# Half of a gather replaced by a table lookup, and part of the dense layers moved behind the sums loop

## The diff under test

- Of the four `dinv` gathers of each edge chunk two stay. For the other two tiles the degree of `src` is looked up as that of `dst` is, four chunks ahead (`LS = 2`, `AHEAD = 4`), and its root taken in the same chain; a second `place` computes rows and columns for the sources.
- The one-hot codes, made by VectorE, become step codes made by ScalarE (`Sign`), against a table of differences (`steps`) that TensorE makes once.
- The first 31 dense chunks run as before; of the last 18 only the first layernorm and its store do, with a second store to `x1m`. Their layers run in `dense_late`, after the sums loop.
- In the sums loop the lookups get two sets of three PSUM banks; `ps_w` and `ps_ag` have one bank each instead of two, `fsum` has three buffers instead of two.
- The dense loops are unrolled in full. GpSimd no longer takes part in the start of the messages loop; it waits for the stores of `out` before its first scatter of results.

```diff
+LS = 2
+LW = (TPC + LS) * P
+AHEAD = 4
+NOW = CH - 18
...
+    def early(self):
+
+        return 0 <= self.n < NOW
+
+    def late(self):
+
+        return NOW <= self.n < CH
...
+        x1m = nc.dram_tensor("x1m", (N, D), F32).ap()
...
-        ps_w = [ps[0:D, s, :] for s in range(2)]
-        ps_ag = [ps[:, 3 + s, 0:EF] for s in range(2)]
-        look_bank = lambda s, t: (5, 6, 7, 2)[2 * s + t // 2]
-        ps_look = [[ps[:, look_bank(s, t), (t % 2) * LC:(t % 2 + 1) * LC] for t in range(TPC)] for s in range(2)]
+        ps_w = ps[0:D, 0, :]
+        ps_ag = ps[:, 3, 0:EF]
+        look_bank = lambda s, t: (5, 6, 4, 7, 2, 1)[3 * s + t // 2]
+        ps_look = [[ps[:, look_bank(s, t), (t % 2) * LC:(t % 2 + 1) * LC] for t in range(TPC + LS)] for s in range(2)]
...
 # ScalarE, dense
+                if n.late():
+                    dst_ap, parts = x_chunk(n.n, x1m)
+                    act.dma_start(dst_ap, x_in[0:parts, n.slot, :]).then_inc(d_st1m[n.slot], 16)
...
 # ScalarE, sums
+                if c.n < CH:
+                    act.wait_ge(q_row[c.slot], rows_landed(c))
+                    if c.n + AHEAD >= 2:
+                        act.wait_ge(q_look, c.n + AHEAD - 1)
...
+                    for i in range(LQ):
+                        ins = act.activation(l_hot[c.slot][:, i, looked(c)], l_row[:, c.slot, looked(c)], ACT.Sign,
+                                             bias=step_r[:, i:i + 1])
+                    ins.then_inc(q_hot, 1)
...
 # TensorE, sums
+            def look(b, tiles):
+
+                for t in tiles:
+                    for g in range(LQ):
+                        for a in range(2):
+                            mm = pe.matmul(ps_look[b.slot][t], l_hot[b.slot][:, g, t * P:(t + 1) * P], steps[:, g, a, :],
+                                           start=g == 0 and a == 0, stop=g == LQ - 1 and a == 1)
+                return mm
...
                 if b.real():
                     pe.wait_ge(q_w, b.n + 1)
-                    if b.after(2):
-                        pe.wait_ge(q_f, b.n - 1)
+                    if b.n >= 1:
+                        pe.wait_ge(q_f, b.n)
...
+                    look(b, range(0 if b.real() else TPC, TPC + LS if b.back(-AHEAD).real() else TPC)).then_inc(q_look, 1)
                 if d.real():
                     pe.wait_ge(q_f, d.n + 1)
-                    if d.after(2):
-                        pe.wait_ge(q_v, 6 * (d.n - 1))
+                    if d.n >= 1:
+                        pe.wait_ge(q_v, 6 * (d.n - 1) + 5)
...
+            each_chunk(sums_pass, 2, 3, -AHEAD)
+            pe.sem_inc(m_start, 1)
+            pe.wait_ge(m_start, 3)
+
+            def dense_late(c):
+                b = c.back(2)
+                if c.late():
+                    pe.wait_ge(d_xm[c.slot], 16 * late_before(c.slot, c.n + 1))
+                    blocks_in(c)
+                if b.late():
+                    centred(b)
+                if c.late():
+                    layers(c)
+
+            each_chunk(dense_late, 4, 2, NOW)
...
 # VectorE, index arithmetic ahead of the first gather
+            def place(node, column, look, base):
+
+                dve.tensor_scalar(rtm2, node, J // LQ - 1, None, ALU.bitwise_and).then_inc(s_ri, 1)
+                then(dve.tensor_scalar(rsrc, node, 11, 2, ALU.arith_shift_right, ALU.logical_shift_left), s_ri, base + 2)
+                then(dve.tensor_tensor(column, rsrc, rtm2, ALU.add), s_ri, base + 3)
+                dve.tensor_scalar(rtm2, node, 2, LQ - 1, ALU.arith_shift_right, ALU.bitwise_and).then_inc(s_ri, 1)
+                then(dve.tensor_scalar(rsrc, node, 4, P - 1, ALU.arith_shift_right, ALU.bitwise_and), s_ri, base + 5)
+                then(dve.scalar_tensor_tensor(look, rtm2, float(P), rsrc, ALU.mult, ALU.add), s_ri, base + 6)
+
...
+            place(rtmp, rows[:, 7, :], rlook[0], 5)
+            place(rsorted, rscol, rlook[1], 11)
...
 # VectorE, sums
+                if c.real():
+                    dve.wait_ge(q_pow, RS * (d.n + AHEAD))
+                    dve.wait_ge(g_d[c.n % 4], 16 * (TPC - LS) * (c.n // 4 + 1))
+                    dve.tensor_copy(d_all[:, c.n * TPC:c.n * TPC + LS], rstds[other][:, 2 * TPC:ew]).then_inc(q_put, 1)
...
-                    for i in range(LQ):
-                        ins = dve.tensor_scalar(l_hot[:, c.slot, i, :], l_row[:, c.slot, :], iota_r[:, i:i + 1],
-                                                None, ALU.is_equal)
-                    ins.then_inc(q_hot, 1)
...
 # GpSimd
-                for t in range(TPC):
+                for t in range(LS, TPC):
                     column = c * TPC + t
                     pool.indirect_dma_start(d_all[:, column:column + 1], None, dinv_t, at(c, t)).then_inc(g_d[c % 4], 16)
...
-            for i in range(2):
-                pool.wait_ge(d_st[i], 16 * ((CH - 1 - i) // 2 + 1))
-            pool.sem_inc(r_start, 1)
-            pool.wait_ge(r_start, 4)
...
+                if n == LEAD:
+                    for i in range(2):
+                        pool.wait_ge(d_st[i], 16 * ((CH - 1 - i) // 2 + 1))
```

More of the change, by code:

```diff
@@ L65, in real, with each_chunk @@
         return not isinstance(self.n, int) or 0 <= self.n < CH
+    def early(self):
+        return 0 <= self.n < NOW
+    def late(self):
+        return NOW <= self.n < CH
     def after(self, k):
         return not isinstance(self.n, int) or self.n >= k
[L72 to L88, removed]
+def each_chunk(body, unroll, skew, first=0):
+    for n in range(first, CH + skew):
         body(Chunk(unroll, n // unroll, n % unroll))
@@ L172, in build @@
         rwin = xT[0:ROWS, 0, 0:RE + 2].bitcast(I32)
-        rlook = rows[:, 6, :].bitcast(F16)[:, 0:RE]
+        rlook = [rows[:, 6, i * P:(i + 1) * P].bitcast(F16) for i in range(2)]
+        rscol = cT[0:ROWS, 768:768 + RE]
         rsrc = xT[0:ROWS, 0, 260:260 + RE].bitcast(I32)
@@ L198, in build @@
         parts = xT[:, 0, :].bitcast(BF16)[:, 0:LQ * 2 * LC].rearrange("p (g a b) -> p g a b", g=LQ, a=2)
-        l_hot = sq[:, :, :].rearrange("p a b -> p (a b)").bitcast(BF16).rearrange("p (s g e) -> p s g e", s=2, g=LQ)
-        l_row = cT[:, 0:EC].bitcast(F16).rearrange("p (s e) -> p s e", s=2)
-        l_sel = xT[:, 1, 0:TPC * LC].rearrange("p (t b) -> p t b", t=TPC)
+        steps = zT[:, 0, :].bitcast(F16)[:, 0:LQ * 2 * LC].rearrange("p (g a b) -> p g a b", g=LQ, a=2)
+        l_hot = [a[:, :, :].rearrange("p a b -> p (a b)").bitcast(F16)[:, 0:LQ * LW].rearrange("p (g e) -> p g e", g=LQ)
+                 for a in (sq, outb)]
+        l_row = cT[:, 0:LW].bitcast(F16).rearrange("p (s e) -> p s e", s=2)
+        l_sel = [a[:, 1, t * LC:(t + 1) * LC] for a, n in ((xT, TPC), (zT, LS)) for t in range(n)]
         halves = lambda a: [a[:, i * EC:(i + 1) * EC] for i in range(2)]
@@ L282, in build @@
         d_st1 = [sem(f"d_st1_{i}") for i in range(4)]
+        d_st1m = [sem(f"d_st1m{i}") for i in range(4)]
+        d_xm = [sem(f"d_xm{i}") for i in range(4)]
         d_T = sem("d_T")
@@ L294, in build @@
         d_st = [sem(f"d_st{i}") for i in range(2)]
+        m_start = sem("m_start")
+        m_v = sem("m_v")
+        m_pow = sem("m_pow")
         q_w = sem("q_w")
@@ L307, in build @@
         q_ed = sem("q_ed")
+        q_put = sem("q_put")
+        q_step = sem("q_step")
         q_part = sem("q_part")
@@ L349, in x_chunk, with late_before, looked, rows_landed @@
             return t[bass.ds(c * NCH, NCH), :].rearrange("(p j) d -> p (j d)", j=J), P
+        def late_before(slot, n):
+            return sum(i % 4 == slot for i in range(NOW, n))
+        def looked(c):
+            return slice(0 if c.real() else EC, LW if c.back(-AHEAD).real() else EC)
+        def rows_landed(c):
+            return 16 * sum((0 <= n < CH) + (0 <= n + AHEAD < CH) for n in range(-AHEAD + (c.n + AHEAD) % 2, c.n + 1, 2))
         def settled(eng):
@@ L522, in dense, with load_late @@
                     act.wait_ge(d_st1[nxt.slot], 16 * nxt.turn)
-                    act.wait_ge(d_T, 2 * (nxt.n - 3))
+                    if late_before(nxt.slot, nxt.n):
+                        act.wait_ge(d_st1m[nxt.slot], 16 * late_before(nxt.slot, nxt.n))
+                    act.wait_ge(d_T, 2 * min(nxt.n - 3, NOW))
                     load(nxt)
-            run_chunks(act, dense, 4, 8, 6, ahead=2)
+            each_chunk(dense, 4, 6)
+            def load_late(n):
+                src_ap, parts = x_chunk(n, x1m)
+                act.dma_start(x_in[0:parts, n % 4, :], src_ap).then_inc(d_xm[n % 4], 16)
+            for i in range(4):
+                act.wait_ge(d_st1[i], 16 * ((CH - 1 - i) // 4 + 1))
+                act.wait_ge(d_st1m[i], 16 * late_before(i, CH))
+            for n in range(NOW, NOW + 4):
+                load_late(n)
             def sums_pass(c):
                 g, h = c.back(4), c.back(5)
+                if c.n < CH:
+                    act.wait_ge(q_row[c.slot], rows_landed(c))
+                    if c.n + AHEAD >= 2:
```

(250 more changed lines are left out.)

126 lines of the change are left out of this document (75 added, 51 removed).

## What the kernel has to compute

```python
deg = ones(N).at[src].add(1);  dinv = rsqrt(deg)
y = segment_sum((dinv[src] * dinv[dst])[:, None] * x[src], dst, N) + (dinv * dinv)[:, None] * x
x = layernorm(x + y)
h = gelu(concat(x[src], x[dst], edge_attr) @ W_m1 + b_m1)
boxes = segment_sum(gelu(h @ W_m2 + b_m2), dst, N)
c = gelu(concat(x, boxes) @ W_c1 + b_c1)
out = layernorm(x + x + gelu(c @ W_c2 + b_c2))
```

## Where the time went without the edit

| what | before |
|---|---|
| time, median of 3 runs (lowest to highest) | 1619.24 us (1617.99 to 1620.47) |
| the profiled execution's own time, and its span | 1622.44 us, 1620.8 us |
| busy: TensorE, VectorE, ScalarE, GpSimd | 1008.6, 1141.8, 698.0, 1209.5 us |
| TensorE granted clock, mean | 0.848 of full speed |
| HBM read, written | 77.90 MB, 68.11 MB |

### Its profile

How to read it: one execution, slowest core, us unless ns; L and a number is a source line. 1 busy time by engine, 2 the same in 40 slices (tenths; PEclk the granted TensorE clock), 3 DMA queues, 4 the chain that set the end, 5 groups by cost and what they waited for, 6 DMA issues and landing times. The chain is left out here.

```text
span 1620.8 us, 23487 instructions
## 1 busy us (share of the span) xinstructions
PE 1008.6 (62%) x5753; PEld 600.2 (37%) x5753; DVE 1141.8 (70%) x3597; ACT 698.0 (43%) x1572; POOL 1209.5 (75%) x1188
## 2 busy tenths in 40 slices
PE   1992777777777775576666662004999999920000
PEld 0220344444444443466566662002555555510000
DVE  2998899999999996699999996002777777720000
ACT  1792666666666664033333333002666666610000
POOL 0787777777777777777777777777777777777775
PEclk9995899999999998778888896556999999965555
DMA  5102455555555652111111220012333333100000
GB/s 152 24 20 47 141 181 179 188 196 192 179 179 187 191 177 90 51 41 41 41 41 52 59 62 29 23 40 58 84 75 82 78 78 79 55 23 23 22 19 8
DMA packets 111479, 141.25 MB, mean 87 GB/s; under 512 B 60676, under 2 KB 71721, under 8 KB 111305
## 3 DMA queue, kind: packets, MB, share of 16 engines
q10 hardware_dynamic: 27527, 80.42, 14.5%
q0 software_dynamic: 37632, 29.82, 8.2%
q1 hardware_dynamic: 46230, 30.00, 7.3%
HBM read 77.90 MB, written 68.11 MB: 90 GB/s over the span
## 5 line engine op out<-in xcount | busy, mean ns | idle before, releaser
L1234 POOL DMA_INDIRECT x_all<-in_x_dram,idx x392 | 432.1, 1102 | 160.8 <-issue 119.2
L1254 POOL DMA_INDIRECT x1t<-x_all,idx x196 | 196.4, 1002 | 59.7 <-issue 59.1
L1279 POOL DMA_INDIRECT out_dram<-x_all,idx x196 | 195.7, 998 | 59.7 <-issue 58.8
L1244 POOL DMA_INDIRECT d_all<-dinv_t,idx x196 | 192.8, 984 | 59.8 <-issue 52.5
L1270 POOL DMA_INDIRECT x_all<-x1t,idx x196 | 190.2, 970 | 61.4 <-issue 53.2
L708 PE MATMUL ps<-xT,sq 128*128 128x196 bf16 x1568 | 185.5, 291 | 51.5 <-DVE xT L1105 47.0
L708 PEld LDWEIGHTS ps<-xT,sq 128*128 128x128 bf16 x1568 | 167.1, 115 | 64.4 <-issue 52.2
L666 PE MATMUL ps<-xT,wx_d 64*96 64x512 f32 x392 | 138.4, 641 | 38.4 <-ACT cT L508 38.4
L1146 DVE TENSOR_TENSOR_SCAN x_in<-x_in,ps 64x512 f32<-64x512 f32 x49 | 62.9, 1284 | 123.3 <-PE ps L753 120.7
L536 ACT ACTIVATE t_e<-vc_e 128x64 f32<-128x64 f32 x196 | 47.7, 244 | 235.4 <-DVE vc_e L1099 235.4
L508 ACT ACTIVATE cT<-ps,bc 96x512 f32<-96x512 f32 x196 | 123.0, 678 | 3.5 <-PE ps L666 3.4
(11 more groups left out here) (154 smaller groups left out, 2335.0 us busy)
## 6 DMA issues: line engine op xcount, KB each, us to landing
x_in<-in_x_dram ACTq DMA_DIRECT2D x48, 512.0 KB, 4.0
x1t<-x_in ACTq DMA_DIRECT2D x48, 512.0 KB, 4.7
out_dram<-outb ACTq DMA_DIRECT2D x48, 512.0 KB, 4.9
x_in<-next_t SPq DMA_DIRECT2D x49, 256.0 KB, 3.4
x_all<-in_x_dram,idx POOLq DMA_INDIRECT x392, 2.7
mask<-prev_t SPq DMA_DIRECT2D x49, 128.0 KB
cT<-look_t SPq DMA_DIRECT2D x49, 128.0 KB
d_all<-dinv_t,idx POOLq DMA_INDIRECT x196
```

The lines of the kernel that those rows point to most:

```text
L1234: pool.indirect_dma_start(x_e[:, c, t, h, :], None, x, at(c, h * TPC + t)).then_inc(g_x[c % 4], 16)
L1244: pool.indirect_dma_start(d_all[:, column:column + 1], None, dinv_t, at(c, t)).then_inc(g_d[c % 4], 16)
L1254: pool.indirect_dma_start(x1t, at(c, 2 * TPC + t), x_e[:, c, t, 1, :], None, bounds_check=N - 1, oob_is_err=False).then_inc(q_sc[c % 4], 16)
L1279: pool.indirect_dma_start(out, at(k, 3 * TPC + t), x_e[:, k, t, 0, :], None, bounds_check=N - 1, oob_is_err=False).then_inc(r_sc[n % 4], 16)
```

## Expected

GpSimd's gapless stream of indirect DMAs was taken to set the end: 1619 − 126 (98 gathers) + 3 (second `place`) = 1496 us, if the other engines keep ahead. Predicted 1497 us, range 1486 to 1525.

## Timing with the edit

Change in run time: -6.7%.

| | before | after |
|---|---|---|
| time, median (lowest to highest) | 1619.06 us (1617.99 to 1620.47) | 1510.88 us (1509.43 to 1511.33) |
| ratio | | 0.933 (95% interval 0.9314 to 0.9346) |
| span of the profiled execution | 1620.8 us | 1509.6 us |
| busy: TensorE, VectorE, ScalarE, GpSimd | 1008.6, 1141.8, 698.0, 1209.5 us | 1039.8, 1160.7, 864.0, 1123.6 us |
| HBM read, written | 77.90, 68.11 MB | 90.41, 77.51 MB |

What follows compares the result with a forecast made beforehand.

Steps and rivals of the forecast that it cites:

- that idle time, 401 us: GpSimd's five groups of indirect DMAs: 401 us idle just before them, claimed to be almost all issue.
- The term for the 98 gathers: GpSimd's stream: taking out 98 of 196 `dinv` gathers saves half of 192.8 + 59.8 us, 126 us.
- the other engines would keep ahead: Engines feeding GpSimd: sums end near 935 us, scatters near 980, late chunks near 1125, messages near 1440.
- some 40 us of slack: Messages loop: last result near 1440 us, wanted near 1480 us, so some 40 us remain.
- The fear for the sums loop: Single `ps_w`, `ps_ag` banks and Sign passes serialize engines, 9.5 us a pass; end near 1640 us; slower kernel 0.05.
- 6.5 us of work a pass: TensorE in the sums loop: 16 more matmuls at 0.116 us raise its work from 4.6 to 6.5 us.
- 3 us were forecast for the second `place`: Ahead of the first gather: six dependent VectorE operations before the index copies add some 3 us.

## Review

### Why the prediction was right in kind, and 14 us too low

**The main cause.** GpSimd issues indirect DMAs from its first gather to the end: before, 1609 of 1620.8 us were its five groups and the idle time just before them. (The prediction called that idle time, 401 us, almost all issue; 343 us were, and 42 were the wait for VectorE ahead of the first gather.) The change takes 98 of these instructions out, half of the gathers of `dinv`, and the kernel is 108 us faster. With only these 98 issued again in the changed kernel, into columns that nothing reads, it took 1627.0 us, 0.4% above the kernel before; they measured 92.8 us busy and 29.9 us idle there, 122.7 us. So the gain comes from taking them out, and a lighter VectorE or the moved layers give none without that.

**The term for the 98 gathers was right.** It was half of what the `dinv` group held in busy and idle time, 126 us. The stage of `dinv` gathers fell by 129.8 us, from 252.6 to 122.8. The group had held some slow instructions (984 ns on average, 948 now), and these are gone as well.

**That the other engines would keep ahead was right, and it is what the rest of the change buys.** With the 98 gathers left out of the kernel before, and nothing put in their place, the time was 1524.4 us: the sums loop delivers its last row at 998 us, and GpSimd, ready to scatter from 724 us, stood idle 32 us longer in that stage. With the lookups, but all layers ahead of the sums loop, it was 1529.9 us, for the same reason (31 us more of idle time). With 18 chunks' layers behind the loop the last row comes at 947 us, and the scatters run without a gap. The messages deliver their last result at 1462 us, 34 us before the scatters that take it start, where some 40 us of slack had been forecast.

**The fear for the sums loop was not borne out.** It was that single banks for two PSUM tiles and the Sign passes would put the engines in series, at 9.5 us a pass. A pass took 6.4 us, and VectorE was busy for 175 of 180 us. TensorE had more slack than forecast, 5.2 instead of 6.5 us of work a pass: the forecast took 0.116 us a matmul from the loop before, where its granted clock was 0.84, and it measured 0.093 us now, at 1.00 and with more lookups in the mix.

**What was missed: GpSimd's instructions are not of a fixed length.** The sum took each remaining stage at its old length. But the gathers from `x1t` grew by 9.1 us and the scatters to `out` by 6.9 us, with 0.9 us more idle time at most: an instruction took 1017 instead of 970 ns on average, and 1034 instead of 998. Work that had been over before now runs beside these stages. In each of the 18 dense chunks whose layers were moved, VectorE adds twice the layers' input, the tile `xT`, to their output, `zT` (128x1024). These 18 late additions lie between 955 and 1118 us, most of them in the gather stage (979 to 1238). The messages overlap the scatters for 223 us instead of 75: 1238 to 1461 us, before 1356 to 1431.

For the gathers the cause is shown: with one operand of the late additions taken from PSUM instead of SBUF (old contents in place of `xT`), nothing else changed, the gathers' mean fell to 954 ns and the time from 1510.9 to 1499.6 us. For the scatters it is read from the trace: VectorE's second scan of a messages pass has both inputs in SBUF, and 11 of the scatters that began during one took 1.73 to 1.97 us instead of 0.98, 9.6 us more in all; in the kernel before three did, 2.6 us in all. That difference, 7.0 us, fits the 6.9 us of the stage, but no run removed the scan's second SBUF input.

The Trainium skill states this in "SBUF — State Buffer", section "Who interferes with whom": a VectorE instruction with two SBUF inputs contends with a GpSimd instruction that reads SBUF, and one with at most one SBUF input, outside the two-port modes, does not. The traces agree, for indirect DMAs that take their offsets from `idx`, a tile in SBUF: 17 of the 18 late additions with both inputs in SBUF lengthened a gather or a scatter, and with one input in PSUM none did.

The kernel before already held such longer gathers. Its gathers of `x` took 1102 ns on average, where the shortest took 943. In each of its 49 dense passes VectorE's last operation of the first layernorm, with both inputs in SBUF, lengthened one gather, by 0.87 us on average and 42.7 us in all (start, us, then the instruction):

```profile
349.60 1.22 DVE L993 SCALAR_TENSOR_TENSOR x_in<-drstd,x_in 128x1024 f32<-128x1024 f32 x1
349.77 1.88 POOL L1234 DMA_INDIRECT x_all<-in_x_dram,idx  x1 [0.30 <-issue]
```

The changed kernel still pays 35 us for that operation, more than for the late additions (12.7 us) and the scans in the scatter stage (9.6 us) together. No run here removed it.

**Smaller terms.** The first gather came 5.4 us later, where 3 us were forecast for the second `place`, VectorE's index arithmetic for the sources. That took 2 us, and VectorE's work ahead of it ran 3.3 us later in this execution (one operation at 33.26 instead of 29.96 us); why is open. In the three runs made from the changed kernel the first gather came at 48.8 to 53.1 us. The stage of the gathers of `x` fell by 4.1 us, which was not forecast; with all layers ahead of the sums loop it was back at 551.5 us, so moving the layers did that. In all: −129.8 + 5.4 − 4.1 + 1.3 + 9.1 + 6.9 = −111.2 us of span. That the forecast was only 14 us too low is partly luck: 16 us of longer gathers and scatters were left out of it, but so were some 8 us by which the `dinv` and `x` stages fell further than it had them.

### What to carry to other kernels

Where one engine's stream fills the span, count what leaves that stream, then check for each later stage that its inputs come early enough: leaving out the 98 gathers alone gave 95 us here, and the lookups and the reordering that kept inputs ahead the rest of 108. When work is moved, ask also what it will now run beside. A late addition with both inputs in SBUF cost the gather that began during it 0.8 us, and reading one operand from PSUM made that vanish (with a stand-in for the operand; no run kept the values). Two inputs in SBUF need not be the only case: 45 gathers of `x` beside the histogram's one-hot codes, which VectorE makes from one tile in SBUF and one scalar a partition, were 0.40 us longer on average in the kernel before, and no run varied that.

### What the hardware showed that was not expected

The order of the two starts decides who pays, and by how much. In the messages loop of the kernel after, three scans with both inputs in SBUF (1.27 us alone) meet scatters (0.98 us alone):

```profile
1263.80 1.27 DVE L1336 TENSOR_TENSOR_SCAN x_in<-x_in,xT 64x512 f32<-64x512 f32 x1
1263.90 1.97 POOL L1467 DMA_INDIRECT out_dram<-x_all,idx  x1 [0.30 <-issue]
...
1270.04 0.98 POOL L1467 DMA_INDIRECT out_dram<-x_all,idx  x1 [0.31 <-issue]
1270.16 1.27 DVE L1336 TENSOR_TENSOR_SCAN x_in<-x_in,xT 64x512 f32<-64x512 f32 x1
...
1276.40 1.33 DVE L1336 TENSOR_TENSOR_SCAN x_in<-x_in,xT 64x512 f32<-64x512 f32 x1
1276.49 0.99 POOL L1467 DMA_INDIRECT out_dram<-x_all,idx  x1 [0.30 <-issue]
```

A scatter that starts 0.10 us after the scan takes 1.97 us, and ends 0.80 us after the scan does. One that starts 0.12 us before it costs nobody anything. One that starts 0.09 us after it makes the scan 0.06 us longer and is itself undisturbed. The other scans of this kernel agree: nine scatters that started 0.08 to 0.09 us after a scan were undisturbed, with scans 0.05 to 0.07 us longer, and all eleven that started 0.10 to 0.34 us after one ended 0.80 us after it. So GpSimd passes at the cost of at most 0.07 us, and where it starts one or a few hundredths of a microsecond later it waits for the whole scan.

The same page, "SBUF — State Buffer" of the Trainium skill, says in its section "SBUF: two separate sides" that whichever of the two starts first has the shared pair of ports for its whole instruction and the other is blocked. GpSimd's wait agrees with that. But a scatter that started first held no scan up, not for the rest of its 0.98 us, and here the measurement decides.
